# Group statistics from one aggregate, a new order of q and k in the first stacking, and two input loads issued at other steps, in a convolution-attention block on one core

## The chip, the cores and the metric

The kernel runs on one core of a Trainium2 chip. The metric is device time in microseconds (us) for one launch, the median of several runs. A profiled execution gives the trace, which has its own time and its own span (first to last instruction). The engines are PE (TensorE), with PEld for its weight loads, DVE (VectorE), ACT (ScalarE), POOL (GpSimd) and SP (SyncE, which here only issues DMAs); "SPq" and "ACTq" in a row mean that the queue of SP or ACT issues a DMA.

## The reference, cut to what matters

Eight images of 32 x 32 tokens and 192 channels go through two residual layers, each behind a group norm with 32 groups of 6 channels over all 1024 tokens:

```python
x = x + attention(_gn(x), w_qkv, w_o)                      # 12 heads of 16, softmax over 1024 keys
x = x + mixer(_gn(x), w1, b1, w2, b2, bias_w, bias_b)      # 2-D FFT, block MLP, inverse FFT, plus a linear bias

def _gn(v, G=32, eps=1e-05):
    g = v.reshape(B_, H_, W_, G, C_ // G)
    m = jnp.mean(g, axis=(1, 2, 4), keepdims=True)
    s = jnp.var(g, axis=(1, 2, 4), keepdims=True)
    return ((g - m) / jnp.sqrt(s + eps)).reshape(v.shape)
```

## The kernel before, in words

**Batches and steps.** A prologue prepares image 0, then a body runs once for each of the eight images ("batches" here), and a tail finishes the last one. A body has 48 steps, 16 for each of three groups of four heads. In each step PE makes four score tiles (`score_tile`, line 1251), four tiles of the same scores in the other orientation from which DVE takes the row maxima 11 steps ahead (`max_tile`, line 1289; DVE line 1049), and the products of the probabilities with v (`pv`, line 1313), while ACT takes the exponentials (line 938). The maxima tiles and everything else go through a ring of four PSUM banks.

**Pieces.** The rest of the work is cut into pieces, put at steps by hand in `PREP_AT` (the next image's norm, q, k and v) and `POST_AT` (the last image's output projection, second norm and mixer). Each engine walks the same order. The pieces of this story: `turn` puts the channels on partitions as three "thirds" (each partition holds three channels); `stats` and `gather` make the mean and variance of each third on DVE (lines 1078, 1084); `mean` and `var` each sum over the partitions of a group by PE matmuls with the constant matrix `groups` (`of_groups`, line 1347, three accumulating matmuls, one for each third; a float32 matmul is two instructions in the trace), DVE copies the result out, and POOL does the small arithmetic (lines 833 to 859); `qk` makes twelve quarters of q and k (line 1336), of which ACT keeps one rounded part (line 964) and DVE the remainder (line 1102).

**qk_parts.** The twelve `qk` pieces fill three columns of `qk_parts`, four pieces each: column 0 holds q of groups 0 and 1, column 1 q of group 2 and k of group 0, column 2 k of groups 1 and 2. Before a column is overwritten, ACT waits until what was in it has been stacked. SP's `stack` copies them by DMA into `q_stack` and `k_stack`, six DMAs for each of "q0", "q1" (the two halves of q) and "k". In the prologue ACT issues three of the six for k of group 0 (line 997), SP the rest.

**SP's order.** SP issues nearly all DMAs in program order: in step 5 of a group the inverse sums, in steps 5 and 13 of each group `shifts` (the turned row maxima into `q_stack`, after a wait on DVE), in step 7 `pack` (eight DMAs of the normalised output to `o_t`), the stacks in steps 10, 11 and 13, and behind their pieces the regroupings between partitions: `regroup_rows` behind `dftw` (steps 25 to 28 of 48), `stack_spectrum` behind `dfth` (31 and 33), `regroup_mixed` behind `mix2` (42), `regroup_lines` behind `idfth` (46). PE waits for all `regroup_rows` at its first `dfth` piece (step 30). The load of image b + 2 into `x_in` stands at step 26 (`LOAD_AT`), that of the residual copy `x_res` at step 30 (`RESIDUAL_AT`); both are 768 KB. `x_in` is first read at step 0 of the next body, `x_res` at step 10.

**Prologue.** SP issues the identity, image 0, the two copies of the q and k weights (`w_raw`) and of the v weights (`wv`) alternating, the other constants, then image 1 and the mixer's weights. POOL waits for all four weight loads, reorders them in 18 copies (line 895), and only then comes to the arithmetic of `mean`. Between these pieces PE runs `keep_busy` matmuls (line 1320), whose results nobody reads; the tail has some too (`BUSY_LATE`).

```python
            def of_groups(bank_, values):
                for c in range(THIRDS):
                    last = mm(bank_[:, 0:1], const("groups"), values[:, c:c + 1],
                              start=(c == 0), stop=(c == 2))
                return last
```

Of the kernel before, what the change touches and what calls it, by code (L numbers as in the profile page):

```python
# [8 lines left out]
ALU = mybir.AluOpType  # L9
# [32 lines left out]
QUARTER = TOK // 4  # L42

# [63 lines left out]
RESIDUAL_AT = 30  # L107
LOAD_AT = 26
# [93 lines left out]
def constants():  # L202
# [42 lines left out]
    groups = (of_group[:, None] == of_group) / (2 * GROUP)  # L245
# [12 lines left out]
def build(nc, consts, x, w_qkv, w_o, w1, b1, w2, b2, bias_w, bias_b, out):  # L258
# [3 lines left out]
    with ctx:  # L262
# [35 lines left out]
        mean_var = sb("mean_var", [P, 2, THIRDS, 2])  # L298
# [286 lines left out]

        def regroup_rows(eng, b, k):
# [26 lines left out]
        def regroup_lines(eng, b, tiles=range(NT)):  # L613
# [3 lines left out]
            for t in tiles:  # L617
# [11 lines left out]
                     ("dftw", 3): 3, ("dfth", 5): 2, ("mix2", 4): 6, ("lin", 7): 4}  # L629
# [7 lines left out]
        def _(sp):  # L637
# [11 lines left out]
            def stack(b, g, part_of, odds=(0, 1)):  # L649

                group = g if part_of != "k" else NG + g

                last = {"q0": 2, "q1": 3, "k": 3}[part_of]
                prep_taken(sp, b, "qk", 4 * (group // 2) + last)
                alone(sp)
                after(sp, scores_made, TILES * (NG * (b - 1) + g + 1))
                for n, odd in itertools.product(range(len(Q_PARTS)), odds):
                    at = 64 * odd + n * HD
                    to = slice(at, at + HD)
                    rows = slice(64 * (group % 2) + 32 * odd, 64 * (group % 2) + 32 * (odd + 1))  # L660
# [11 lines left out]
            def shifts(b, g, half):  # L672
                after(sp, shift_split, 2 * halves(b, g, half) + 2)
                for n, odd in itertools.product(range(2), range(2)):
                    row = 64 * odd + KQ + n
                    sp.dma_start(q_stack[row:row + 1, g, half, :, :].bitcast(F32),
                                 shift[HMAX // 2 * odd:HMAX // 2 * (odd + 1), n, :].bitcast(F32)
                                 ).then_inc(shift_in, 16)
# [38 lines left out]
            def prologue():  # L717
# [21 lines left out]
                for half in range(2):  # L739
                    rows = slice(ROWS * half, ROWS * (half + 1))  # L740
                    sp.dma_start(w_raw[rows, :, :], w_rows[:, :, 0:2 * C]).then_inc(weights_loaded, 16)
                    sp.dma_start(wv[rows, :, :], w_rows[:, :, 2 * C:3 * C]).then_inc(weights_loaded, 16)
                sp.dma_start(cst[:, n:n_const], consts[:, n:n_const]).then_inc(constants_loaded, 16)
# [8 lines left out]
                for g in range(NG):  # L752
                    for part_of in ("q0", "k", "q1"):
                        stack(0, g, part_of, (0,) if (g, part_of) == (0, "k") else (0, 1))
                    if g == 1:
                        shifts(0, 0, 0)

            def body(b, prep, post):
                first = isinstance(b, int) and b == 0
                for u in range(IN_BODY):  # L760
# [23 lines left out]
                    if u in shift_steps(prep):  # L784
                        shifts(*next_half(b, u))
# [33 lines left out]
        def _(pool):  # L819
# [6 lines left out]
            def moments(which, b):  # L826

                q = calc[:, which]
                done = calc_done[which]
                mean, var = mean_var[:, which, :, 0], mean_var[:, which, :, 1]  # L830
                of_group = q[:, 0, 0:1].broadcast_to([P, THIRDS])
                group_value_taken(which, b, "mean")
                nc.gpsimd.tensor_tensor(q[:, 1, :], mean, of_group, ALU.subtract).then_inc(done, 1)  # L833
                pool.wait_ge(done, CALCS * b + 1)
                nc.gpsimd.tensor_tensor(q[:, 2, :], q[:, 1, :], q[:, 1, :], ALU.mult).then_inc(done, 1)
                pool.wait_ge(done, CALCS * b + 2)
                nc.gpsimd.tensor_tensor(q[:, 3, :], q[:, 2, :], var, ALU.add).then_inc(done, 1)
# [93 lines left out]
        def _(act):  # L931
# [17 lines left out]
            def prep_piece(b, kind, k, bank_):  # L949
# [9 lines left out]
                if kind == "qk":  # L959

                    for g in range(2 if k < 4 else NG):
                        after(act, stacked[g], STACK_INCS * b)
                        after(act, stacked_second[g], SECOND_INCS * b)
                    nc.scalar.copy(qk_parts[:, 0, k // 4, token_quarter(k)],  # L964
                                   bank_[:, 0:QUARTER]).then_inc(part0_done, 1)

# [21 lines left out]
            def prologue():  # L988

                for no, (kind, k) in enumerate(PREP):  # L990
                    prep_piece(0, kind, k, early_bank(no))
                    if (kind, k) == ("qk", 11):
                        prep_taken(act, 0, "qk", 7)
                        act.wait_ge(stack_ones, 1)
                        for n in range(len(Q_PARTS)):
                            at = 64 + n * HD
                            act.dma_start(k_stack[at:at + HD, 0:2, :].bitcast(F32),
                                          qk_parts[64 + 32:P, K_PARTS[n], 1, :].bitcast(F32)
                                          ).then_inc(stacked[0], 16)

# [39 lines left out]
        def _(dve):  # L1040
# [32 lines left out]
            def follow(which, b, kind, k):  # L1073
# [6 lines left out]
                if kind == "gather":  # L1080
                    dve.wait_ge(stats_done[which], 6 * b + 3)
                    alone(dve)
                    for c in range(THIRDS):
                        nc.vector.bn_aggr(mean_var[:, which, c, :],
                                          stats[:, which, c, :]).then_inc(stats_done[which], 1)
# [6 lines left out]
            def prep_piece(b, kind, k, bank_):  # L1092
# [6 lines left out]
                if kind == "qk":  # L1099
                    dve.wait_ge(part0_done, 12 * b + k + 1)  # L1100
                    cols = token_quarter(k)
                    nc.vector.tensor_tensor(qk_parts[:, 1, k // 4, cols], bank_[:, 0:QUARTER],  # L1102
                                            qk_parts[:, 0, k // 4, cols].bitcast(F32),
# [135 lines left out]
        def _(pe):  # L1239
# [147 lines left out]
            def prep_piece(b, kind, k, bank_):  # L1387
# [4 lines left out]
                if kind == "mean":  # L1392
                    pe.wait_ge(stats_done[0], 6 * (b + 1))
                    last = of_groups(bank_, mean_var[:, 0, :, 0])
                if kind == "var":
                    pe.wait_ge(calc_done[0], CALCS * b + 3)
                    last = of_groups(bank_, calc[:, 0, 3, :])
# [9 lines left out]
            def post_piece(b, kind, k, bank_):  # L1407
# [3 lines left out]
                if kind == "mean":  # L1411
                    pe.wait_ge(stats_done[1], 6 * (b + 1))
                    last = of_groups(bank_, mean_var[:, 1, :, 0])
                if kind == "var":
                    pe.wait_ge(calc_done[1], CALCS * b + 3)
                    last = of_groups(bank_, calc[:, 1, 3, :])
# [247 lines left out]
```

## Time and profile before

| what | before |
|---|---|
| median of 3 runs | 1474.7 us (1470.56 to 1479.0) |
| the profiled execution: time, span | 1474.24 us, 1472.4 us |
| busy share of the span: PE, DVE, ACT, POOL | 96%, 79%, 69%, 13% |
| mean granted TensorE clock | 0.986 of full speed |
| share of DVE in the chain that ended last | 7% |

The chain that ended last follows the work back from the last instruction, at each step to what released it. Work on it sets the time; work beside it is free as long as it stays beside it. The busy share of PE says little by itself, since matmuls are pipelined and their ends are modelled.

### The profile page before, as it was taken

What the parts mean: (1) busy time and instruction counts of PE and PEld (TensorE: products, weight loads), DVE (VectorE), ACT (ScalarE), POOL (GpSimd) and SP (SyncE); (2) the same over time, 40 slices, a digit from 0 to 9 for tenths busy, and PEclk for the clock granted to TensorE, in tenths of its full rate; (3) what the DMA queues carried; (4) which work ended last, traced back from release to release, by engine and by line L of the source; (5) the groups of instructions that cost most, each with busy time, mean ns of one, the idle gap of its engine ahead of it and who ended that gap; (6) DMA issues with size and microseconds to landing.
All of it is one profiled execution on the core that took longest, in us unless ns stands there. A gap on an engine that the chain in (4) does not pass through costs nothing.

```text
span 1472.4 us, 27421 instructions
## 1 busy us (share of the span) xinstructions
PE 1414.4 (96%) x9984; PEld 682.2 (46%) x9984; DVE 1156.4 (79%) x2155; ACT 1009.3 (69%) x2018; POOL 187.6 (13%) x277
## 2 busy tenths in 40 slices
PE   6999889999999999999999999998999999999978
PEld 4543334545444454544545444544545454434455
DVE  4888888987899879987799878986799878988041
ACT  1267777677767777677767777676776777677812
POOL 2000001030013000040011200040010400040000
PEclk9699999999999999999999999999999999999999
DMA  7400431242430533333430523324322324312213
GB/s 149 78 12 17 95 66 29 44 106 74 84 88 24 121 83 61 69 86 87 94 84 21 127 67 72 74 65 91 88 62 50 82 76 87 88 30 65 64 44 89
DMA packets 100606, 106.37 MB, mean 72 GB/s; under 512 B 24760, under 2 KB 77560, under 8 KB 100472
## 3 DMA queue, kind: packets, MB, share of 16 engines
q1 hardware_dynamic: 98616, 102.80, 30.6%
q10 hardware_dynamic: 1856, 1.82, 0.6%
q8 instruction: 80, 1.31, 0.4%
q14 instruction: 54, 0.44, 0.1%
HBM read 26.99 MB, written 6.67 MB: 23 GB/s over the span
## 4 chain that ended last, share of the span: by engine, by line
PE 85%; DVE 7%; DMA 3%; SPq 2%; issue 1%; ACT 1%; POOL 0%; ACTq 0%; POOLq 0%; DVEq 0%
PE o_acc L1313 24%; PE ring L1289 16%; PE scores L1251 16%; PE ring L1336 10%; DVE row_max L1049 5%; PE ring L1325 3%; PE ring L1449 2%; PE ring L1436 2%; PE ring L1442 2%; PE ring L1355 2%; PE ring L1347 1%; PE ring L1428 1%; DMA rows_b<-rows_a 1%; PE ring L1455 1%; SPq L667 1%
## 5 line engine op out<-in xcount | busy, mean ns | idle before, releaser
L1049 DVE TENSOR_REDUCE row_max<-ring 128x1 f32<-128x512 f32 x1536 | 973.9, 682 | 180.9 <-PE ring L1289 174.6
L938 ACT ACTIVATE probs<-scores 128x512 f32<-128x512 f32 x1536 | 829.0, 600 | 260.6 <-PE scores L1251 259.7
L1289 PE MATMUL ring<-k_stack,q_stack 48*128 48x512 f32 x1536 | 592.5, 463 | 26.2 <-DVE row_max L1049 16.5
L1251 PE MATMUL scores<-q_stack,k_stack 50*128 50x512 f32 x1536 | 594.8, 460 | 1.3 <-ACT probs L938 1.2
L1313 PE MATMUL o_acc<-probs,v_aug 128*18 128x512 f32 x3072 | 405.5, 600 | 2.4 <-ACT probs L938 1.2
L1251 PEld LDWEIGHTS scores<-q_stack,k_stack 50*128 50x128 f32 x1536 | 243.7, 185 | 314.1 <-ACT probs L938 300.2
L1289 PEld LDWEIGHTS ring<-k_stack,q_stack 48*128 48x128 f32 x1536 | 247.6, 187 | 147.4 <-DVE row_max L1049 95.7
L583 POOL TENSOR_TENSOR inv_all<-o_raw,inv_all 128x1024 f32<-128x1024 f32 x23 | 54.5, 2371 | 573.9 <-DMA inv_all<-inv_rows 573.9
L1313 PEld LDWEIGHTS o_acc<-probs,v_aug 128*18 128x18 f32 x3072 | 52.0, 96 | 122.7 <-issue 86.9
L1336 PE MATMUL ring<-xt,w_qk 64*128 64x256 f32 x540 | 67.9, 379 | 1.3 <-DVE xt L1088 1.3
L1336 PEld LDWEIGHTS ring<-xt,w_qk 64*128 64x128 f32 x540 | 53.7, 186 | 11.7 <-DVE row_max L1049 3.8
L964 ACT CAST qk_parts<-ring 128x256 fp32r<-128x256 f32 x90 | 29.2, 375 | 35.6 <-PE ring L1336 34.9
L1102 DVE TENSOR_TENSOR qk_parts<-ring,qk_parts 128x256 fp32r<-128x256 f32 x90 | 34.0, 417 | 22.2 <-ACT qk_parts L964 22.0
L878 POOL COPY v_aug<-v_new 128x512 f32<-128x512 f32 x24 | 14.3, 619 | 243.0 <-ACT v_new L958 214.5
L1436 PE MATMUL ring<-cst,rows_b 128*96 128x128 f32 x240 | 34.7, 295 | 7.8 <-DMA rows_b<-rows_a 7.8
L978 ACT COPY rows_a<-ring 128x384 f32<-128x384 f32 x59 | 28.5, 483 | 19.4 <-PE ring L1455 9.2
L833 POOL TENSOR_TENSOR calc<-mean_var,calc 128x3 f32<-128x3 f32 x16 | 3.1, 194 | 299.0 <-DVE calc L1124 214.2
L1449 PE MATMUL ring<-mix_b,spec_a 97*128 97x96 f32 (+1 forms) x304 | 37.2, 274 | 0.7 <-ACT spec_a L986 0.7
L1336 PE MATMUL ring<-wo,o_t 64*128 64x192 f32 x366 | 35.6, 324 | 1.8 <-DVE tok_n L1128 1.0
L1436 PEld LDWEIGHTS ring<-cst,rows_b 128*96 128x96 f32 x240 | 28.2, 169 | 19.4 <-issue 8.7
L1449 PEld LDWEIGHTS ring<-mix_b,spec_a 97*128 97x128 f32 (+1 forms) x304 | 33.2, 176 | 8.5 <-issue 7.4
L1121 DVE TENSOR_TENSOR x<-ring,x 128x192 f32<-128x192 f32 x60 | 18.8, 352 | 23.1 <-PE ring L1336 23.0
(159 smaller groups left out, 1058.5 us busy)
## 6 DMA issues: line engine op xcount, KB each, us to landing
q_stack<-qk_parts SPq DMA_DIRECT2D x288, 64.0 KB, 2.3
k_stack<-qk_parts SPq DMA_DIRECT2D x141, 128.0 KB, 4.1
inv_all<-inv_rows SPq DMA_DIRECT2D x23, 512.0 KB
rows_b<-rows_a SPq DMA_DIRECT2D x122, 96.0 KB, 2.8
x_in<-in_x_dram SPq DMA_DIRECT2D x8, 768.0 KB, 6.4
x_res<-in_x_dram SPq DMA_DIRECT2D x8, 768.0 KB, 5.2
spec_b<-spec_a SPq DMA_DIRECT2D x60, 102.0 KB, 2.5
o_t<-inv_all SPq DMA_DIRECT2D x184, 32.0 KB, 1.9
```

The source lines that it names most:

```text
L583: ops.tensor_tensor(inv_all[:, :], o_raw[:, :], inv_all[:, :], ALU.mult).then_inc(o_normed, 1)
L938: nc.scalar.activation(probs[:, GH * (s % 2) + h, :], scores[:, n % SCORE_BANKS, :], ACT.Exp, scale=SCALE).then_inc(probs_made, 1)
L1049: nc.vector.tensor_reduce(row_max[:, which, m:m + 1], max_bank(b, g, unit, i), AX.X, ALU.max).then_inc(max_taken, 1)
L1102: nc.vector.tensor_tensor(qk_parts[:, 1, k // 4, cols], bank_[:, 0:QUARTER], qk_parts[:, 0, k // 4, cols].bitcast(F32), ALU.subtract).then ...
L1251: mm(scores[:, n % SCORE_BANKS, :], k_stack[rows, 2 * g + hp, P * kt:P * (kt + 1)], q_stack[rows, g, half, hp, :], start=True, stop=True). ...
L1289: mm(max_bank(b, g, unit, i), q_stack[rows, g, half, hp, P * qt:P * (qt + 1)], k_stack[rows, 2 * g + hp, HALF * which:HALF * (which + 1)], ...
L1313: last = mm(o_acc[32 * h:32 * h + VW, 0, :], v_aug[:, g, kt, h, :], probs[:, GH * (s % 2) + h, :], start=(kt == 0), stop=(kt == NT - 1), s ...
L1325: last = mm(bank_[ROWS * half:ROWS * (half + 1), P * t:P * (t + 1)], src[:, t + NT // 2 * half, third::THIRDS], ident, start=True, stop=True)
L1336: out.append(mm(banks[half][:, 0:n], lhs, rhs, start=(c == 0), stop=(c == 2)))
L1355: return mm(bank_[:, 0:2 * C], const("iw"), rows_b[:, 2 * k:2 * k + 2, :], start=True, stop=True)
L1436: last = mm(bank_[0:CH, P * n:P * n + f.shape[1]], rows_b[:, j, CH * chunk:CH * (chunk + 1)], f, start=True, stop=True)
L1449: last = mm(to[:, :, blk, :], hidden[:, blk, P * k:P * k + n], mix_b[:, blk, :], start=True, stop=True)
```

## The change

**Statistics.** One aggregate on DVE now takes the statistics of all three thirds, so a partition has one mean and one variance instead of three. `of_groups` is one matmul instead of three, the constant is scaled by three, and POOL's first three operations are one column wide.

**Order of qk.** Column 1 of `qk_parts` is made first, then column 0, then 2 (`PARTS`), in the prologue and in every body. In the prologue "k" is stacked ahead of "q0" and "q1"; for group 0 SP issues all of k and half of q0, and ACT the other half of q0. The first `shifts` is shared between SP and ACT.

**Loads.** SP waits for image 0 before it issues any weights; their order is `w_raw` twice, constants, `wv` twice. `LOAD_AT` goes from step 26 to 22, `RESIDUAL_AT` from 30 to 38.

**Tail.** The `keep_busy` run behind the last `mix2` piece has four matmuls instead of six.

```diff
+PARTS = (1, 0, 2)
-RESIDUAL_AT = 30
-LOAD_AT = 26
+RESIDUAL_AT = 38
+LOAD_AT = 22
...
-    groups = (of_group[:, None] == of_group) / (2 * GROUP)
+    groups = (of_group[:, None] == of_group) * (THIRDS / (2 * GROUP))
-        mean_var = sb("mean_var", [P, 2, THIRDS, 2])
+        mean_var = sb("mean_var", [P, 2, 2])
...
+        def shifts(eng, b, g, half, odds=(0, 1)):
+            after(eng, shift_split, 2 * halves(b, g, half) + 2)
+            for n, odd in itertools.product(range(2), odds):
...
-                     ("dftw", 3): 3, ("dfth", 5): 2, ("mix2", 4): 6, ("lin", 7): 4}
+                     ("dftw", 3): 3, ("dfth", 5): 2, ("mix2", 4): 4, ("lin", 7): 4}
-                prep_taken(sp, b, "qk", 4 * (group // 2) + last)
+                prep_taken(sp, b, "qk", 4 * PARTS.index(group // 2) + last)
...
-                for half in range(2):
-                    rows = slice(ROWS * half, ROWS * (half + 1))
+                halves_of = [slice(ROWS * half, ROWS * (half + 1)) for half in range(2)]
+                sp.wait_ge(x_loaded, 16)
+                for rows in halves_of:
                     sp.dma_start(w_raw[rows, :, :], w_rows[:, :, 0:2 * C]).then_inc(weights_loaded, 16)
+                sp.dma_start(cst[:, n:n_const], consts[:, n:n_const]).then_inc(constants_loaded, 16)
+                for rows in halves_of:
                     sp.dma_start(wv[rows, :, :], w_rows[:, :, 2 * C:3 * C]).then_inc(weights_loaded, 16)
-                sp.dma_start(cst[:, n:n_const], consts[:, n:n_const]).then_inc(constants_loaded, 16)
...
-                    for part_of in ("q0", "k", "q1"):
-                        stack(0, g, part_of, (0,) if (g, part_of) == (0, "k") else (0, 1))
+                    for part_of in ("k", "q0", "q1"):
+                        stack(0, g, part_of, (0,) if (g, part_of) == (0, "q0") else (0, 1))
                     if g == 1:
-                        shifts(0, 0, 0)
+                        shifts(sp, 0, 0, 0, (0,))
...
-                nc.gpsimd.tensor_tensor(q[:, 1, :], mean, of_group, ALU.subtract).then_inc(done, 1)
+                nc.gpsimd.tensor_tensor(q[:, 1, 0:1], mean, of_group, ALU.subtract).then_inc(done, 1)
...
-                    for g in range(2 if k < 4 else NG):
+                    for g in range(2 if PARTS[k // 4] == 0 else NG):
                         after(act, stacked[g], STACK_INCS * b)
                         after(act, stacked_second[g], SECOND_INCS * b)
-                    nc.scalar.copy(qk_parts[:, 0, k // 4, token_quarter(k)],
+                    nc.scalar.copy(qk_parts[:, 0, PARTS[k // 4], token_quarter(k)],
...
-                            act.dma_start(k_stack[at:at + HD, 0:2, :].bitcast(F32),
-                                          qk_parts[64 + 32:P, K_PARTS[n], 1, :].bitcast(F32)
+                            act.dma_start(q_stack[at:at + HD, 0, 0, :, :].bitcast(F32),
+                                          qk_parts[32:64, Q_PARTS[n], 0, 0:HALF].bitcast(F32)
                                           ).then_inc(stacked[0], 16)
+                shifts(act, 0, 0, 0, (1,))
...
-                    for c in range(THIRDS):
-                        nc.vector.bn_aggr(mean_var[:, which, c, :],
-                                          stats[:, which, c, :]).then_inc(stats_done[which], 1)
+                    nc.vector.bn_aggr(mean_var[:, which, :],
+                                      stats[:, which, :, :].rearrange("p c n -> p (c n)")
+                                      ).then_inc(stats_done[which], 1)
...
-                for c in range(THIRDS):
-                    last = mm(bank_[:, 0:1], const("groups"), values[:, c:c + 1],
-                              start=(c == 0), stop=(c == 2))
+                last = mm(bank_[:, 0:1], const("groups"), values, start=True, stop=True)
                 return last
...
-                    to = slice(P * (k // 4), P * (k // 4 + 1))
+                    to = slice(P * PARTS[k // 4], P * (PARTS[k // 4] + 1))
```

## Rows read from the trace of the kernel before

**Rows 1.** Busy time by batch: stretch and length, busy us by engine, clock, DMA share, GB/s.

```profile
280.99:449.19 168.20, 167.94 (x1232) 81.09 (x1232) 142.36 (x268) 125.63 (x253) 24.25 (x32) 1.00 0.34 78
...
954.91:1129.55 174.64, 169.75 (x1232) 82.63 (x1232) 142.33 (x268) 125.69 (x253) 24.22 (x32) 0.98 0.33 75
```

**Rows 2.** The page's chain that ended last, share of the span by engine.

```profile
PE 85%; DVE 7%; DMA 3%; SPq 2%; issue 1%; ACT 1%; POOL 0%; ACTq 0%; POOLq 0%; DVEq 0%
```

**Rows 3.** The chain in one batch: start us, us on the chain, what.

```profile
454.20 0.76 PE ring L1347 x6
...
467.17 1.29 DVE row_max L1049 x2
```

**Rows 4.** The timeline of the same stretch, DVE; in brackets its idle time before.

```profile
457.12 1.29 DVE L1049 TENSOR_REDUCE row_max<-ring 128x1 f32<-128x512 f32 x2 [0.18 <-PE ring L1289]
```

**Rows 5.** The timeline of the prologue: start us, us, engine, line, what.

```profile
4.29 0.59 SPq L743 DMA_DIRECT2D cst<-in_constants_dram  x1
...
6.94 2.87 PE L1325 MATMUL scores<-cst,x_in 128*64 128x128 f32 x48 [1.21 <-DMA x_in<-in_x_dram]
...
10.94 3.46 POOL L895 COPY w_qk<-xt 128x64 f32<-128x64 f32 x18 [7.02 <-DMA wv<-in_L_conv_w_qkv_dram]
...
15.24 0.83 PE L1347 MATMUL ring<-calc,cst 128*128 128x1 f32 x6 [1.32 <-POOL calc L837]
...
20.45 1.57 PE L1336 MATMUL ring<-xt,w_qk 64*128 64x256 f32 x12 [1.26 <-DVE xt L1088]
...
24.34 3.86 SPq L667 DMA_DIRECT2D q_stack<-qk_parts  x6
...
29.33 1.47 ACTq L997 DMA_DIRECT2D k_stack<-qk_parts  x2
```

**Rows 6.** DMA issues of the first 45 us: count, KB each, median us to landing.

```profile
cst<-in_constants_dram SPq DMA_DIRECT2D x1, 544.5 KB, 7.7
...
cst<-in_constants_dram SPq DMA_DIRECT2D x1, 64.0 KB, 2.0
```

**Rows 7.** DMA issues of the whole span, same columns.

```profile
q_stack<-qk_parts SPq DMA_DIRECT2D x288, 64.0 KB, 2.3
k_stack<-qk_parts SPq DMA_DIRECT2D x141, 128.0 KB, 4.1
...
x_res<-in_x_dram SPq DMA_DIRECT2D x8, 768.0 KB, 5.2
...
rows_b<-spec_b ACTq DMA_DIRECT2D x1, 24.0 KB, 4.0
```

**Rows 8.** The chain at the end of the first stacking.

```profile
29.98 6.44 DMA k_stack<-qk_parts
```

**Rows 9.** Busy time of the same stretch, columns as in rows 1.

```profile
30.00:36.50 6.50, 0.41 (x1) 0.00 (x0) 0.00 (x0) 0.00 (x0) 0.00 (x0) 0.77 1.05 151
```

**Rows 10.** SP's timeline in the batch from 255 to 373 us.

```profile
263.87 3.74 SPq L662 DMA_DIRECT2D k_stack<-qk_parts  x6
...
303.25 5.31 SPq L709 DMA_DIRECT2D o_t<-inv_all  x8
...
320.92 2.51 SPq L589 DMA_DIRECT2D rows_b<-rows_a  x4
...
372.87 1.34 SPq L607 DMA_DIRECT2D rows_b<-spec_b  x2
```

**Rows 11.** The chain in the batch of 174.64 us.

```profile
997.55 8.27 DMA rows_b<-rows_a
```

**Rows 12.** The chain in the tail.

```profile
1414.64 0.32 DVE mean_var L1084 x3
...
1417.06 0.81 PE ring L1347 x6
...
1450.82 5.35 PE o_acc L1320 x12
```

**Rows 13.** The timeline of the tail, ACT's last DMA issue behind `mix2`.

```profile
1453.02 0.96 ACTq L610 DMA_DIRECT2D rows_b<-spec_b  x1
```

More of the change, by code:

```diff
@@ L584, in normalise_o @@
                               ALU.mult).then_inc(o_normed, 1)
+        def shifts(eng, b, g, half, odds=(0, 1)):
+            after(eng, shift_split, 2 * halves(b, g, half) + 2)
+            for n, odd in itertools.product(range(2), odds):
+                row = 64 * odd + KQ + n
+                eng.dma_start(q_stack[row:row + 1, g, half, :, :].bitcast(F32),
+                              shift[HMAX // 2 * odd:HMAX // 2 * (odd + 1), n, :].bitcast(F32)
+                              ).then_inc(shift_in, 16)
         def regroup_rows(eng, b, k):
@@ L670, in stack @@
                                      ).then_inc((stacked, stacked_second)[half][g], 16)
[L672 to L678, printed above, removed]
             def sums_down(slot):
@@ L784, in body @@
                     if u in shift_steps(prep):
-                        shifts(*next_half(b, u))
+                        shifts(sp, *next_half(b, u))
                     for part in (START, MID):
@@ L829, in moments @@
                 done = calc_done[which]
-                mean, var = mean_var[:, which, :, 0], mean_var[:, which, :, 1]
-                of_group = q[:, 0, 0:1].broadcast_to([P, THIRDS])
+                mean, var = mean_var[:, which, 0:1], mean_var[:, which, 1:2]
+                of_group = q[:, 0, 0:1]
                 group_value_taken(which, b, "mean")
-                nc.gpsimd.tensor_tensor(q[:, 1, :], mean, of_group, ALU.subtract).then_inc(done, 1)
+                nc.gpsimd.tensor_tensor(q[:, 1, 0:1], mean, of_group, ALU.subtract).then_inc(done, 1)
                 pool.wait_ge(done, CALCS * b + 1)
-                nc.gpsimd.tensor_tensor(q[:, 2, :], q[:, 1, :], q[:, 1, :], ALU.mult).then_inc(done, 1)
+                nc.gpsimd.tensor_tensor(q[:, 2, 0:1], q[:, 1, 0:1], q[:, 1, 0:1], ALU.mult).then_inc(done, 1)
                 pool.wait_ge(done, CALCS * b + 2)
-                nc.gpsimd.tensor_tensor(q[:, 3, :], q[:, 2, :], var, ALU.add).then_inc(done, 1)
+                nc.gpsimd.tensor_tensor(q[:, 3, 0:1], q[:, 2, 0:1], var, ALU.add).then_inc(done, 1)
             def inverse_std(which, b):
@@ L1080, in follow @@
                 if kind == "gather":
-                    dve.wait_ge(stats_done[which], 6 * b + 3)
+                    dve.wait_ge(stats_done[which], 4 * b + 3)
                     alone(dve)
-                    for c in range(THIRDS):
-                        nc.vector.bn_aggr(mean_var[:, which, c, :],
-                                          stats[:, which, c, :]).then_inc(stats_done[which], 1)
+                    nc.vector.bn_aggr(mean_var[:, which, :],
+                                      stats[:, which, :, :].rearrange("p c n -> p (c n)")
+                                      ).then_inc(stats_done[which], 1)
                 if kind == "normalise":
@@ L1101, in prep_piece @@
                     cols = token_quarter(k)
-                    nc.vector.tensor_tensor(qk_parts[:, 1, k // 4, cols], bank_[:, 0:QUARTER],
-                                            qk_parts[:, 0, k // 4, cols].bitcast(F32),
+                    nc.vector.tensor_tensor(qk_parts[:, 1, PARTS[k // 4], cols], bank_[:, 0:QUARTER],
+                                            qk_parts[:, 0, PARTS[k // 4], cols].bitcast(F32),
                                             ALU.subtract).then_inc(prep_by_dve, 1)
@@ L1392, in prep_piece @@
                 if kind == "mean":
-                    pe.wait_ge(stats_done[0], 6 * (b + 1))
-                    last = of_groups(bank_, mean_var[:, 0, :, 0])
+                    pe.wait_ge(stats_done[0], 4 * (b + 1))
+                    last = of_groups(bank_, mean_var[:, 0, 0:1])
                 if kind == "var":
                     pe.wait_ge(calc_done[0], CALCS * b + 3)
-                    last = of_groups(bank_, calc[:, 0, 3, :])
+                    last = of_groups(bank_, calc[:, 0, 3, 0:1])
                 last.then_inc(prep_made, 1)
@@ L1411, in post_piece @@
                 if kind == "mean":
-                    pe.wait_ge(stats_done[1], 6 * (b + 1))
-                    last = of_groups(bank_, mean_var[:, 1, :, 0])
+                    pe.wait_ge(stats_done[1], 4 * (b + 1))
+                    last = of_groups(bank_, mean_var[:, 1, 0:1])
                 if kind == "var":
                     pe.wait_ge(calc_done[1], CALCS * b + 3)
-                    last = of_groups(bank_, calc[:, 1, 3, :])
+                    last = of_groups(bank_, calc[:, 1, 3, 0:1])
                 if kind == "spread":
```

## The prediction

> **What bounds the kernel now.** I read the chain that ended last first, since it says whose work sets the time: 85% of the span is PE's and 7% DVE's [rows 2]. So a matmul removed from a body should be worth its own time, and work removed from DVE, POOL or ACT little. Then the busy time by batch: a quiet batch takes 168.20 us with PE busy for 167.94 and DVE for 142.36; one batch takes 174.64 with the same work and a lower clock, so 6.4 us there are a stall [rows 1]. The chain inside that batch names it: a `regroup_rows` DMA on the path for 8.27 us [rows 11]. Then the chain in a quiet batch, for the price of the pieces touched [rows 3], and prologue and tail apart, because there the engines work one after another [rows 5, 8, 12].
>
> **Statistics in the bodies.** Each `mean` and `var` piece is six instructions on PE, and the chain gives such a piece 0.76 us [rows 3]. Two of six stay: 0.25, so 0.51 less. There are four such pieces for each of eight images, 32; two lie in the prologue, two in the tail, 28 in bodies: 28 x 0.51 = 14.2 us. What could eat it is DVE: behind the post `mean` and `var` the chain passes to the row maxima at 467.17 [rows 3], and DVE's waits for PE between them are short, three rows of 0.17 to 0.18, of which one stands [rows 4]. PE comes out 1.0 us earlier over the two pieces; about half of that DVE cannot follow. Ahead of it DVE has two of its three aggregates less, which took 0.32 together in the tail, at 1414.64 [rows 12], 0.2 back. For the `prep` pair I see no such limit. So I take 85%, -12.0. Ends: all of it, -14.2, and half, -7.1. POOL's three operations get narrower, keep their count and lie beside PE's steps; I count them at nothing, and without that cover they would still cost no more than now.
>
> The Trainium skill ("TensorE: Matmul & The Clock Gate", LDWEIGHTS) gives a weight load as its columns divided by 1.2 in ns, 107 for 128 columns, whatever follows it. By that estimate four instructions less are 0.43, and the bodies give 10.2 instead of 12.0, a time of 1455.8; the trace's 0.76 for six is 0.127 each, somewhat more, and the sum goes by the trace.
>
> **The two loads.** `x_in` now goes out ahead of `pack`, which in the batch shown starts at 303.25; the last `regroup_rows` are issued from 320.92 on [rows 10]. A load of that size lands in 5.2 us, as `x_res` does [rows 7], so it is gone by about 309, before even a slow one would meet them. It has been moved past `pack` (eight DMAs), the first two regroupings and six of `q1`; of these only `pack` now queues behind it, and nothing waits for `pack` until the sums of the next group nine steps later. `x_res` has been moved past the spectrum stacks, the inverse sums and a `shifts`; it goes out around 359, and `regroup_mixed` comes at 372.87 [rows 10], 14 us later. Both waits of these loads are long satisfied, so SP is not held. I take the stall of 6.4 as gone [rows 1], -6.4; the other end is nothing, if such a stall comes from elsewhere or a new meeting makes one.
>
> **The order of qk in the bodies.** Same instructions. The new wait is ACT's: the first pieces now overwrite column 1, so they wait for the stacks of group 2 as well. Those end their issue at 263.87 + 3.74 = 267.6 and land 4.1 later, 271.7 [rows 7, 10]; the first qk matmul of that batch is at 280.99 [rows 1]. Slack 9 us, cost nothing; behind the waiting ACT would stand the exponentials, and PE behind them.
>
> **Prologue, weights.** POOL's copies begin when the last weight has landed, 10.94, and `mean`, `var` (15.24) and qk (20.45) follow in a row [rows 5], so a later landing moves everything. Now the five loads start only when the image is there, 6.94 at the latest [rows 5], and the constants go ahead of `wv`, so POOL waits for all five. Upper end: 2.0 for a small load alone, then the stretch that the queue now needs from the image to the last of the five, 4.29 + 7.7 - 6.94 = 5.1 [rows 5, 6]: 6.94 + 2.0 + 5.1 = 14.0, +3.1. Lower end: nothing, if the image lands so much sooner alone that the start is made up. The loads now overlap the image's, and that overlap is lost, so I take a value near the upper end, +2.2. The `var` piece gives 0.83 x 4/6 = 0.55 back; `mean` nothing, since POOL is still copying. PE idles some 2 us longer ahead of `var`; a pause like the one at 30 to 36.5 let the granted clock fall (mean 0.77 there, so part of it at 1.2 GHz, the lower of its two levels [rows 9]), which could cost up to 1.0 in the first qk pieces; I take none.
>
> **Prologue, stacking.** Now the first maxima tile waits for the last k copies, 29.98 + 6.44 = 36.4 [rows 8]. The same bytes go out, but the large ones first, as soon as the fourth quarter is there, just behind the 24.34 at which q0 starts now; say 24.7. Six of 128 KB and six of 64 KB are 1.18 MB; at the 151 GB/s that the loaded engines gave [rows 9], 7.8 us, and with 2.0 ahead of the first byte 34.5: -1.9. Ends: nothing, if ACT's last issue (up to 30.8 [rows 5]) again lands 6.4 later behind q1; and -3.9, if it lands alone in 2.3 [rows 7]. From there to the first body DVE's maxima set the pace, so what is won or lost stays. The shared `shifts` saves two issues beside those maxima: nothing. Prologue together: 2.2 - 0.55 - 1.9 = -0.3, ends -4.5 and +3.6.
>
> **Tail.** The last `mean` and `var` stand on the chain with 0.81 each, of which one stands [rows 12]: -0.54 each; the aggregates -0.2. `keep_busy` loses four of twelve instructions that took 5.35: 1.8. But it only fills a wait: it ends at 1456.2, and ACT's last regrouping, issued at 1453.02, lands 4.0 later, at 1457.0 [rows 7, 12, 13]. The wait that takes its place is nearly as long, so -0.2, ends nothing and -1.8. Together -1.5, ends -1.3 and -3.1.
>
> **Sum.** -12.0 - 6.4 - 0.3 - 1.5 = -20.2, from the profiled execution's 1474.24: 1454. That execution lies 0.5 under the median of the runs shown, so I shift nothing.
>
> **The rivals.** *The stall stays.* The slow batch could come from a slow transfer wherever it is put. For it: only one of the quiet-looking batches shows it, although all have the same order. Against: the load went out just ahead of the regroupings that were late. 1460. *DVE takes over* and half of the bodies' gain is lost: 7.1 instead of 12.0, 1459. For it, DVE's short waits; against, 26 us of idle DVE per batch [rows 1]. *The prologue grows*: the lower clock reaches into the qk pieces, which run about 8 us until ACT's issue [rows 5]; half of them at 1.2 GHz is +4, 1458. The Trainium skill (the same page, on what is actually happening) calls the low clock the default, released by activity, which speaks against the longer pause. The trace agrees that a pause lowers it [rows 9]. *Little of it arrives*: DVE takes half, the stall stays and the prologue loses 3.6, 1469, no difference that can be told. *Slower*: ACT's new wait at the first qk pieces. Each us by which group 2's stacks land after ACT wants to copy holds exponentials, in seven batches. To be 0.5% slower the kernel must give back 28 us, 4 per batch, so the stacks would have to land 13 us later than now; from 9 us on it costs at all. For it, only four steps lie between the last of these stacks and the pieces; against, the landing of 4.1 [rows 7], which would have to become 17. At 4 us a batch: 1482.
>
> **Chances.** The forecast 0.54 (its own range 1450 to 1458); the stall stays 0.18; DVE takes over 0.10; the prologue grows 0.06; little arrives 0.08; slower 0.04. A measurement of this kernel tells about 0.5%, 7.4 us, from no change, so faster means under 1467.3: 0.54 + 0.18 + 0.10 + 0.06 = 0.88, the same 0.08, slower 0.04. The range: below, all ends on the good side give 1446, which is unlikely together, so 1447; above, it takes in the first three rivals with some loss beside them, 1465.
>
> **What would show it.** Quiet batches of about 166.5 us; `of_groups` pieces of 0.25 on the chain; no `regroup_rows` on the chain in any body and no batch over 168; POOL's copies from about 13; the first maxima tile at about 36; the stage behind the last `mix2` still starting when its DMA lands. I am wrong if quiet batches stay above 167.3 (DVE has the gain), if a long batch remains, if the first maxima tile comes after 38, or if ACT is seen waiting for a stack at step 17.

## The result, and the profile after

The changed kernel takes 1469.95 us (1465.86 to 1473.41, 9 runs) against 1476.79 (1470.56 to 1486.3, 9 runs): ratio 0.9951 [0.9927, 0.9974]. A second set gave 1471.53 and 0.9962 [0.9941, 0.9983]. So the change gains about 6.5 us where 20.2 were forecast: a small gain, but both intervals lie clear of 1. The time lies above the range of 1447 to 1465. The forecast also started from an execution of 1474.24, 2.6 us under this median of before. The profiled execution took 1468.0, span 1466.2, 6.2 less than that of before.

Batches of the changed kernel (stretch and length, busy us by engine, clock, DMA share, GB/s), against [rows 1]:

```profile
285.98:453.56 167.58, 166.40 (x1217) 79.36 (x1216) 142.09 (x264) 125.81 (x253) 24.25 (x32) 1.00 0.36 78
...
955.62:1123.49 167.87, 166.68 (x1216) 79.42 (x1216) 141.98 (x264) 125.95 (x253) 24.25 (x32) 1.00 0.36 78
```

No batch is long any more. In the first batch shown PE is busy for 1.54 us less, 0.10 for each of the 16 instructions that are gone, but over five batches the mean quiet one is only 0.98 shorter (168.48, now 167.50): in the first, the idle time of PE grew from 0.26 to 1.18. The chain of the page has less PE and more DVE in it than [rows 2]:

```profile
PE 81%; DVE 10%; issue 2%; ACT 2%; DMA 1%; POOL 1%; ACTq 0%; SPq 0%; DVEq 0%; POOLq 0%
```

The chain in one batch (start us, us, what), against [rows 3]: the `mean` pieces are no longer on it, `var` is, with 0.31.

```profile
424.56 1.05 PE o_acc L1317 x8
...
426.57 0.59 ACT probs L941
427.16 0.49 ACT o_raw L949
...
427.78 1.05 PE o_acc L1317 x8
...
435.49 0.31 PE ring L1350 x2
...
453.56 2.79 PE ring L1340 x23
...
456.43 0.38 ACT qk_parts L967
...
457.25 0.41 DVE qk_parts L1106
457.66 1.80 DVE row_max L1053 x3
...
460.00 0.98 PE o_acc L1317 x8
```

The prologue's timeline, against [rows 5]:

```profile
6.23 1.31 SPq L743 DMA_DIRECT2D xt<-in_L_conv_w_qkv_dram  x2
6.35 2.87 PE L1329 MATMUL scores<-cst,x_in 128*64 128x128 f32 x48 [0.79 <-DMA x_in<-in_x_dram]
...
14.10 0.38 PE L1350 MATMUL ring<-mean_var,cst 128*128 128x1 f32 x2 [2.96 <-DMA cst<-in_constants_dram]
...
15.17 3.47 POOL L898 COPY w_qk<-xt 128x64 f32<-128x64 f32 x18 [11.26 <-DMA wv<-in_L_conv_w_qkv_dram]
...
19.48 0.58 PE L1350 MATMUL ring<-calc,cst 128*128 128x1 f32 x2 [4.03 <-POOL calc L840]
...
24.46 2.93 PE L1340 MATMUL ring<-xt,w_qk 64*128 64x256 f32 x12 [0.77 <-DVE xt L1092]
```

The image lands 0.6 us sooner, and the statistics don't profit: in both kernels DVE is clearing tiles until 9.63. POOL's copies come 4.2 us later, and the first twelve qk matmuls take 2.93 instead of 1.57. The chain through prologue and tail, against [rows 8, 12, 13]:

```profile
36.48 5.32 DMA q_stack<-qk_parts
...
41.94 1.22 PE ring L1293 x4
...
1407.96 0.37 PE scores L1350 x2
...
1420.96 5.66 DMA rows_b<-rows_a
...
1441.84 1.69 PE scores L1451 x16
...
1445.94 4.32 DMA rows_b<-spec_b
...
1450.40 1.53 PE ring L1457 x4
```

The first maxima tile comes at 41.94 instead of 36.55, from the last copy on ACT's queue, now q's.

Account of the two profiles: +5.4 until the first maxima tile, -0.4 to the second batch's first projections (244.44, now 244.04), -11.05 over five batches (848.56, now 837.51; 6.2 of it the long batch), -0.15 behind (last body -1.0, tail +0.85). Together -6.2. These are single profiles: a second profile of the changed kernel (g2 below) takes 3.6 us more behind the last projections, with two stretches at the lower clock there.

### The profile page after: what moved, and what is told of

Its sections match the earlier page's. It is cut to its first block, busy times and chain, and to the rows that moved or that the text cites. A ratio compares the mean times of both kernels' runs of the same rounds, so it can differ in the third digit from the quotient of the medians.

```text
span 1466.2 us, 27125 instructions
## 1 busy us (share of the span) xinstructions
PE 1402.4 (96%) x9852; PEld 668.4 (46%) x9852; DVE 1153.8 (79%) x2123; ACT 1010.8 (69%) x2018; POOL 187.9 (13%) x277
## 4 chain that ended last, share of the span: by engine, by line
PE 81%; DVE 10%; issue 2%; ACT 2%; DMA 1%; POOL 1%; ACTq 0%; SPq 0%; DVEq 0%; POOLq 0%
PE o_acc L1317 23%; PE ring L1293 16%; PE scores L1255 15%; PE ring L1340 10%; DVE row_max L1053 8%; PE ring L1329 3%; PE ring L1451 2%; PE ring L1444 2%; PE ring L1438 2%; PE ring L1357 2%; PE ring L1430 2%; PE ring L1457 1%; DVE qk_parts L1106 1%; ACT probs L941 1%; PE scores L1340 1%
## 5 line engine op out<-in xcount | busy, mean ns | idle before, releaser
L836 POOL TENSOR_TENSOR calc<-mean_var,calc 128x1 f32<-128x1 f32 x16 | 3.1, 191 | 299.5 <-DVE calc L1128 212.8
L1340 PE MATMUL ring<-bias_t,xt 64*128 64x192 f32 x360 | 36.3, 326 | 0.0
```

Of the source, the lines that this page charges most:

```text
L1340: out.append(mm(banks[half][:, 0:n], lhs, rhs, start=(c == 0), stop=(c == 2)))
```

## The experiments

**How the runs spread.** The kernel before, beside which every timed kernel ran, has 119 runs from 1467 to 1487 us. With each stands its mean granted clock, 0.974 to 0.988, and the two go together (correlation -0.87): 1.2 us for each 0.001 of clock. So I also give each kernel's time against before "at equal clock", from one straight line with this slope through all runs; it is good to 1.1 us, but it misjudges a kernel that changes the clock itself, as fillers do, and it takes out a part of a stall in which the clock falls (6.8 us at the lower level in the long batch of before). The changed kernel stands at -5.9 in its first set and -5.8 in the second.

**e1: the old loads in the changed kernel.**

```diff
-                sp.wait_ge(x_loaded, 16)
+                (w_raw, wv, w_raw, wv, constants, without a wait)
```

> The changed kernel with the prologue's weight loads in the old order and without the wait for image 0; all else as changed. Theory one, the wait made the prologue longer: POOL's copies begin at 10.9 again instead of 15.2, qk begins at about 20 and at the full clock, the first maxima tile comes at about 35.5 instead of 41.9, and the time is 6 us under the changed kernel, about 0.991 of the kernel before. Rival, the new stacking order is what costs: qk begins at about 20 but the first maxima tile still comes at 39 or later, and the time is at most 3 us under the changed kernel, 0.994.

1467.07 us, 0.9944 [0.9922, 0.9966], -7.3 at equal clock. POOL's copies start at 11.16, the first maxima tile comes at 36.85. The tile moves as theory one says (5.1 sooner), but the time is only 2.9 under the changed kernel's, and 1.4 at equal clock, which is the rival's figure.

**e2: the new loads alone in the kernel before** (wait and order).

> The kernel before with the new weight loads alone (wait for image 0, new order). Theory one: qk at about 24.5 to 25, partly at 1.2 GHz, the first maxima tile at about 42 to 43, time +6 us, 1.004. Rival, the wait is paid back because the image lands earlier: first maxima tile at about 37, time as before, 1.000. Its bodies are the old ones, so it also shows whether a long batch with a late regrouping comes again: if such stalls are the old load order's, one of its batches should be 3 us or more over the shortest.

1482.14 us, 1.0055 [1.003, 1.008]. POOL's copies start at 14.40, the first maxima tile comes at 40.68 (+4.1), with the projections at full clock. One batch took 175.07, though another than in the kernel before. So the new loads cost 4 us ahead of the batches, and they alone make the kernel slower; at equal clock it is +1.5, as small as in e1.

**e3: the statistics alone** (`of_groups`, aggregates, constant, POOL's narrower arithmetic).

> The kernel before with the one aggregate and the one matmul alone. Theory one, half of PE's gain is taken by DVE behind qk and by ACT's copy of the output ahead of step 9: quiet batches of 167.2 to 167.4 us, in all 7 us less plus 1 us in prologue and tail, 0.9945. Rival, the pieces give all that PE saves and the changed kernel loses it by the order of qk: quiet batches of 166.4, 0.991.

1473.29 us, 0.999 [0.9967, 1.0013], -4.9 at equal clock. Batches 167.2 to 168.35, none long although the loads stood at their old steps; first maxima tile 37.97, 1.4 later than in before's first profile, since the first projections took 2.28 and 2.72 instead of 1.57 and 1.67. The batches are near those of theory one, its time is not: the plain times show no gain over before, and only at equal clock does one of 4.9 appear, where seven shorter batches would make 6.3.

**e4: the two load steps alone.**

```diff
-RESIDUAL_AT = 30
-LOAD_AT = 26
+RESIDUAL_AT = 38
+LOAD_AT = 22
```

> The kernel before with the two input loads at the new steps alone. Theory one, the stall in a long batch was the image load in front of the regroupings: no regrouping on the chain in a body, no batch over 169, time 3 to 6 us less, 0.997. Rival, slow transfers come wherever the loads stand: one batch again 3 us or more over the shortest, time as before, 1.000.

1476.35 us, 1.0003 [0.998, 1.0026], -2.5 at equal clock. Batches 168.13 to 168.45, none long. The batches are theory one's, the plain time is the rival's: the 2.5 rest on the comparison at equal clock alone.

**f1: the order of qk alone.**

> The kernel before with the order of the projections alone (k of the first group ahead of its q, and the stacks and shifts that go with it). Theory A, that ACT's copies are still issued after the last quarter of the projections and land 5.3 us behind their issue: first maxima tile 0.9 us earlier than 36.55, near 35.7, batches of 168.2 to 168.5, time within 2 us of the kernel before. Theory B, the prediction's: first maxima tile near 34.6 and 1.9 us off the time. Theory C, that the order in the batches matters too (ACT waits for fewer stacks at the first quarters): quiet batches below 168.0 and 3 us or more off the time.

1473.16 us, 0.9963 [0.9938, 0.9987], -1.0 at equal clock; batches 168.16 to 168.94, none long. Its chain shows where the forecast 1.9 stayed:

```profile
29.42 0.81 ACTq L998
30.26 5.35 DMA q_stack<-qk_parts
35.75 1.22 PE ring L1291 x4
```

ACT's issue stays where it was and its copies land 5.35 us later, 1.1 sooner than k's did; 0.3 of this goes into a slower issue. The tile is theory A's. The plain time is 5.5 under before's, more than A allows; but the batches are not below 168.0, as C has it, and at equal clock 1.0 is left, so I take A. The batches also show that ACT's new wait for stacks, the prediction's rival "slower", costs nothing.

**f2: fillers behind the mean.**

```diff
-        BUSY = (2, 2, 1, 2, 2)
+        BUSY = (2, 2, 5, 2, 2)
```

> The changed kernel with five instead of one filler product behind the mean. Theory A, that 2.3 of the 5.4 us by which the first maxima tile came later are the projections at half clock: granted clock 1.00 in the projections from their first product, which still start near 24.5, last projection at 32.5 instead of 34.8, first maxima tile near 39.6, time 2.3 us under the changed kernel's 1469.95. Theory B, that the clock stays low because of the idle stretch before the mean, whatever follows it: projections take 10.4 us again and the first maxima tile stays at 41.9.

1474.36 us, 0.9975 [0.9954, 0.9996]. Its chain:

```profile
24.24 1.57 PE ring L1340 x12
...
33.96 5.34 DMA q_stack<-qk_parts
39.44 1.22 PE ring L1293 x4
```

The mechanism of theory A holds (39.44, 2.5 sooner), its time does not: no gain over the changed kernel (4.1 more at equal clock, a scale that fillers upset).

**f3 and f4: mean, or variance, as costly as before** (three products into three columns, of which one is read).

```diff
+                for c in range(times):
+                    last = mm(bank_[:, c:c + 1], const("groups"), values, start=True, stop=True)
```

> The changed kernel, in which the products of the group means are issued three times (into three columns, of which one is read), as many as before the change. Theory A, that the means lie beside other work (ACT's copies in one place, VectorE's queue in the other) and the variances alone gave the batches their 0.9 us: quiet batches stay at 167.3 to 167.5, time that of the changed kernel. Theory B, that means and variances each gave half: quiet batches 167.8 and 168.0, time 3.5 us over the changed kernel.

> The changed kernel, in which the products of the variances are issued three times, as many as before the change. Theory A of the run with the means: the batches go back to 168.2 to 168.4, time 6 us over the changed kernel. Theory B: 167.8 to 168.0, 3.5 us over. A third way, that neither of the two runs moves the batches, would put the 0.9 us on VectorE's aggregates and SyncE's queue instead.

Batches of f3, then its chain at the two places shown of the changed kernel (`prep` mean, post `mean`), then batches of f4:

```profile
286.48:454.01 167.53, 166.89 (x1225) 80.24 (x1224) 142.14 (x264) 125.67 (x253) 24.27 (x32) 1.00 0.35 78
621.59:788.86 167.27, 166.91 (x1224) 80.20 (x1224) 142.08 (x264) 125.69 (x253) 24.25 (x32) 1.00 0.36 78
```

```profile
425.00 1.05 PE o_acc L1317 x8
...
426.72 0.76 PE ring L1351 x6
...
428.21 1.05 PE o_acc L1317 x8
...
454.01 2.79 PE ring L1340 x23
...
458.95 0.76 PE ring L1351 x6
...
460.46 0.98 PE o_acc L1317 x8
```

```profile
291.34:459.79 168.45, 167.37 (x1224) 80.23 (x1224) 142.18 (x264) 125.82 (x253) 24.26 (x32) 1.00 0.36 78
796.94:965.11 168.17, 167.43 (x1224) 80.30 (x1224) 142.13 (x264) 125.90 (x253) 24.30 (x32) 1.00 0.36 78
```

With the full price of the mean the batches are as short as without it, with that of the variance they are as long as before the change: theory A in the batches, though not in the times. The chain shows how: from one `o_acc` group to the next it is 3.21 us in f3, with 0.76 of mean in between, and 3.22 in the changed kernel (424.56 to 427.78), where PE waits instead for ACT's copy `o_raw`. At the post `mean` it is the same: from the projections to the `o_acc` group behind the piece f3 takes 6.45 (454.01 to 460.46) with 0.76 of mean in between, the changed kernel 6.44 (453.56 to 460.00), where the chain runs through the copies of the qk parts and DVE's row maxima instead. The times are 1478.1 (0.9993 [0.9971, 1.0016]) and 1485.28 (1.0037 [1.0014, 1.006]), 8 and 15 us over the changed kernel; the batches explain none of it in f3 and some 6.2 in f4. At equal clock the two stand 2.7 and 8.6 over the changed kernel, so most of the rest goes with a lower clock, and 2 to 3 us in each stay open. In f3's profile 6.0 lie behind the last projections of a body, where the granted clock is 0.87 from 1420 to 1460; but g2 and h3 show 0.87 there and take 2 us less.

**g1: copies that wait for their weights alone, and fillers.**

```diff
-                sp.wait_ge(x_loaded, 16)
-        BUSY = (2, 2, 1, 2, 2)
+        BUSY = (2, 2, 3, 4, 2)
-                    sp.dma_start(wv[rows, :, :], ...).then_inc(weights_loaded, 16)
+                    sp.dma_start(wv[rows, :, :], ...).then_inc(wv_loaded, 16)
-                pool.wait_ge(weights_loaded, 16 * 4)
+                pool.wait_ge(weights_loaded, 16 * 2)
```

> The changed kernel without SyncE's wait for the input, with a semaphore of their own for the two loads of wv, so that GpSimd's copies wait for the weights of the projections alone, and with fillers 3 and 4 in place of 1 and 2 behind mean and variance. Theory A, that the load of the weights and the clock are the 5.4 us lost ahead of the first maxima tile: copies at 10 to 11, projections from 19.5 to 20.2 at granted clock 1.00, first maxima tile at 34 to 35.6, time 4 to 7 us under the changed kernel on the same chip. Theory B, that what is won ahead of the first maxima tile is given back in the first body: the first projections of the second batch start at 284 or later, as in the kernel with the old loads, and the time is 0 to 3 us under the changed kernel.

**g2, g3: both kernels once more; g4: six fillers in the tail.**

> The changed kernel, unchanged, a second time. Theory A, that profiles of one kernel differ in the stretches of low granted clock and in little else: quiet batches 167.2 to 167.6 and the first maxima tile at 41.8 to 42.1 again, the stretch of clock 0.50 between 100 and 126 and those behind 1390 of another length, time 1470 plus or minus 3 us. Theory B, that these stretches belong to the kernel: 114 to 122 again and none behind 1390.

> The kernel before, a second profile. Theory A, that its long batch (174.6 us, DMA rows_b 8.3 us on the chain) comes in some executions only, since two of the four profiles with the old load steps show one: batches of 168.2 to 168.9 with or without a long one, in another place if there is one. Theory B, that it belongs to the kernel: 174 to 175 in the sixth batch again.

> The changed kernel with six instead of four filler products behind the last mixing product of the tail. Theory A, that the chain there is SyncE's and ScalarE's issues and the transfer rows_b, not the fillers: last vertical inverse product 6.8 to 6.9 us behind the last mixing product as with four, and the time that of the changed kernel within 2 us. Theory B, that four leave TensorE idle so long that the clock falls at the end: with six the granted clock stays 1.00 from 1446 on and the time is 2 us less or more.

g1: 1469.73 us, 0.9955 [0.9936, 0.9974]; copies at 9.36, first maxima tile at 34.83, 7.4 us sooner than g2's 42.26 on the same chip; the time is 1.8 less. That is B's time, and more is kept than B says: the second batch's first projections start at 281.64, 4.7 sooner than g2's. g4: 1470.89; the product behind the last mixing starts 6.85 us after it, as with four fillers: PE waits for the transfer either way, and nothing is gained or lost.

g2, the changed kernel again: batches 167.24 to 167.59, and the low clock near 114 to 122 is there again, as B says; but two more stretches come at 1426 and 1453, where the first profile has none, as A says.

g3, one execution of 1479.83 us, speaks against the single profile on which the prediction stands. Its chain, then two of its batches:

```profile
20.95 2.93 PE ring L1336 x12
...
39.15 1.22 PE ring L1289 x4
```

```profile
291.93:460.24 168.31, 167.96 (x1232) 81.02 (x1232) 142.33 (x268) 125.64 (x253) 24.21 (x32) 1.00 0.33 78
966.65:1135.21 168.56, 167.98 (x1232) 81.01 (x1232) 142.31 (x268) 125.63 (x253) 24.25 (x32) 1.00 0.34 78
```

The unchanged kernel has its first maxima tile at 39.15 here and not at 36.55, no batch near 174, and 5 us more in total. Of five profiles with the old load steps in an otherwise old or partly changed kernel (before twice, e2, e3, f1), two have a long batch (174.64, 175.07). Theory A.

**h1, h2: g1 without and with the added fillers; h3: the old load steps in the changed kernel.**

> The changed kernel without SyncE's wait for the input and with a semaphore of their own for the loads of wv, fillers as in the changed kernel. Theory A, that fillers ahead of the projections only move low clock to later stretches: projections at half clock for their first 3 us, first maxima tile near 36, and a time of 1466 to 1468, 2 us or more under the kernel with the added fillers. Theory B, that fillers are worth the 1.3 us that they show at the first tile: time 1 to 2 us over that kernel.

> The kernel with the own semaphore and fillers 3 and 4, on the chip of the kernel without added fillers. Theory A: 1469 to 1471 and a mean granted clock of its runs no higher than in the kernel without them, though the prologue runs at full clock. Theory B: 1 to 2 us under the kernel without them.

> The changed kernel with the loads of the input and the residual at their old steps, 26 and 30. Theory A, that the long batch comes in some executions only: 2 to 3 us over the changed kernel, one batch of 173 to 175 in the profile or none. Theory B, that the move was worth the whole stall: 6 us over. Theory C, that it was worth nothing: within 1 us.

h1: 1466.6 us, 0.9937 [0.9918, 0.9957], the lowest of all; first maxima tile 36.35. h2: 1469.37, 0.995 [0.9927, 0.9973], with the tile at 34.77. The fillers start the batches 1.6 sooner and give nothing. This is A's side, but the two intervals overlap. One batch of h1 takes 170.40 although its loads stand at the new steps; the chain in it runs through POOL's `tok_n` and not through a regrouping. h3: 1472.22, 0.9972 [0.9947, 0.9997], 2.8 over the changed kernel at equal clock, longest batch 169.6: A's figure, but the interval overlaps those of the changed kernel, so a small gain by the new steps is likely and not shown.

**Where an earlier start goes.** Granted clock from 100 to 130 us, in the first body, behind the set-up of the mixing tables. Before, first and second profile; changed kernel; h1 (columns as above):

```profile
100.00:130.00 30.00, 27.30 (x185) 12.91 (x181) 23.18 (x45) 17.79 (x35) 1.74 (x7) 0.94 0.01 2
```

```profile
100.00:130.00 30.00, 28.05 (x132) 13.63 (x128) 16.91 (x33) 11.61 (x22) 1.74 (x7) 0.60 0.01 1
```

```profile
100.00:130.00 30.00, 27.33 (x189) 12.02 (x189) 23.28 (x45) 17.02 (x32) 2.33 (x10) 0.89 0.01 2
```

```profile
100.00:130.00 30.00, 27.95 (x127) 13.52 (x127) 17.22 (x34) 12.05 (x23) 1.74 (x7) 0.60 0.01 1
```

| kernel | first maxima tile | to the second batch's first projections | clock 100 to 130 |
|---|---|---|---|
| before, two profiles | 36.55, 39.15 | 244.4, 252.8 | 0.94, 0.60 |
| changed, g2, h3 | 41.94, 42.26, 42.46 | 244.0 each | 0.89 each |
| e2 | 40.68 | 243.7 | 0.94 |
| e1, e4 | 36.85, 36.56 | 247.4, 250.2 | 0.72, 0.60 |
| g1, h2 | 34.83, 34.77 | 246.8, 254.6 | 0.77, 0.60 |
| h1 | 36.35 | 251.3 | 0.60 |
| e3, f1 | 37.97, 35.75 | 247.0, 251.7 | 0.72 each |
| f2, f3, g4 | 39.44, 41.76, 41.52 | 245.5, 244.7, 244.7 | 0.89 each |
| f4 | 42.12 | 249.2 | 0.74 |

In the first body, from 100 us on, the clock is at its lower level (1.2 of 2.4 GHz) for 3 to 24 us. The kernels that start late lost little there, f4 excepted, most of those that start early much: what they win ahead of the batches they partly give back in the first body. That the start decides this isn't shown: the two profiles of before differ as much.

## Why the prediction was wrong

**What bounds the kernel** held: the gain that stayed is that of pieces on PE's chain. Of the four signs of being wrong two came: quiet batches above 167.3 (167.50) and the first maxima tile after 38.

**Statistics, -12.0: the step failed at "for the `prep` pair I see no such limit".** Measured 0.98 per quiet batch where 1.7 was taken, 6.3 over the seven bodies (0.4, five times 0.98, 1.0). The two `var` pieces give nearly all of it (0.76 to 0.31 each; with their old price, f4, the batches are 0.88 longer), the two `mean` pieces nothing (f3). The `prep` one has a limit after all: PE then waits for ACT's `o_raw`. Behind the post `mean` the chain runs through the copy of the qk parts on ACT and DVE and through the row maxima; this is near the prediction's own DVE limit, which it put at 0.3 of the post pair's 1.0 and which takes the whole of the `mean` piece's 0.5. I had priced a piece by its length and not by what PE would wait for next.

Between f4's batches and the changed kernel's, eight instructions make 0.88 in the mean of five, 0.11 each. The Trainium skill ("TensorE: Matmul & The Clock Gate", LDWEIGHTS) gives 0.107 by its rule; the measured price lies between that and my 0.127.

**The stall, -6.4: right in the profile, wrong as a term.** It is an event of some executions: 2 of 6 profiles with the old load steps have it, none of 11 with the new ones, too few to settle what the steps do to it. At equal clock moving the loads gives 2.5 (e4) to 2.8 (h3) on average; in the plain times of e4 it gives nothing. The rival "the stall stays" did not happen, but its doubt was right: such a batch is not in the order of the work alone.

**The prologue, -0.3: measured +5.4.** The weights: 4.2 instead of 2.2, beyond the upper end of 3.1. All five loads are issued from 6.23 on, and the last lands at 15.1; I had bounded the stretch behind the image by a queue that had been filling since 4.29. Not all of the 4.2 is the wait: with the new order and no wait (g1, h1, h2) the last `wv` lands at 11.7 to 12.1, with the old order at 10.8 to 11.1, so the constants ahead of `wv` make about 1 of it. The clock: "I take none" of up to 1.0; the profile has the projections at half clock at first, 2.3, though before's second profile has that too. The order of k and q: 0.8 instead of 1.9, the end "nothing, if ACT's last issue again lands 6.4 later" being nearly right (5.3). In the times the wait costs less than in the profile: e1 and h1 have a mean of 1467.5 over 20 runs, the changed kernel 1470.7 over 21, so 3.2, h1's freer copies included; at equal clock e1 and e2 put it at 1.4 and 1.5.

**The tail, -1.5: measured +0.85.** The two pieces gave 0.44 each. The last `regroup_rows` then took 5.66 instead of 4.83, and ACT's issues of the last lines 1.0 each instead of 0.87 and 0.62. This comes with the new statistics, and the prediction has no term for it: by the median, a `regroup_rows` transfer of 96 KB lands in 3.0 us in each of the twelve profiles with the new statistics, e3's among them, and in 2.8 in each of the other five; the output's 768 KB take 4.3 or 4.4 instead of 4.0. The tiles concerned stand behind `mean_var` in the kernel's list, and that tile is now 32 bytes shorter per partition; whether this is the reason was not tested. The fillers gave nothing, the end that I had named. Median landing in e4, then in e3:

```profile
rows_b<-rows_a SPq DMA_DIRECT2D x122, 96.0 KB, 2.8
```

```profile
rows_b<-rows_a SPq DMA_DIRECT2D x122, 96.0 KB, 3.0
```

**The sum.** Batches -6.3, loads -2.5, order of qk -0.8, wait +3.2 make -6.4; the means of the runs differ by 6.7 (1477.4 and 1470.7). These terms mix profiles, equal clock and plain times, so that they meet is partly luck. On one scale, equal clock, the parts alone (e2 +1.5, e3 -4.9, e4 -2.5, f1 -1.0) make -6.9 where the changed kernel has -5.9: they add up within their errors. Of the rivals, "little of it arrives" (1469, chance 0.08) was it in size: half of the bodies' gain and a prologue that loses more than 3.6; but its third part, the stall that stays, did not come. By my bound of 7.4 us that is no difference, but the measured interval, 0.9927 to 0.9974, does tell it from none.

**The version with the lowest time** is h1: the change without the wait, with POOL's copies held only by the weights that they copy, 1466.6. Its lead over before is clear (0.9937); that over the changed kernel is 3 to 5 us, measured on another chip, with intervals that overlap, and 1.7 at equal clock, so it is not shown.

## What to carry to other kernels

A piece on the chain is worth its length only as far as the next wait behind it stays away: look, at each place, at which other engine comes last if the piece is shorter, and count that place only up to there. An edit of one stage can come with slower transfers in another (here 3.0 instead of 2.8 us), so compare their median landings too. A stall seen once in a profile is not a term of the sum until another execution shows it too. And a wait that serialises loads gets its price from when the last of them can land, counted from a queue that starts empty.

## What the runs showed of the hardware

One kernel's runs differ by up to 1.3%, and 1.2 us go with each 0.001 of mean granted clock; the two profiles of before have clock 0.94 and 0.60 over the 30 us from 100 on. The Trainium skill ("TensorE: Matmul & The Clock Gate", What's actually happening) says that the number of products that a kernel runs at the low clock at its start differs from run to run; the trace agrees, and shows it 100 us into the kernel too. Full clock bought with fillers ahead of the projections (granted 1.00 from 14 to 30 in f2, 0.57 in the changed kernel) came with no higher mean clock of the runs: 0.9825 in f2 against 0.9827 and 0.9812.
